# Expert outputs stored in slot order and gathered per token, index copies on GpSimd taken out

## The diff under test

Index copies fall away in both expert stages: GpSimd's loop over tiles is written out, and each gather reads its indices from `idx` where they lie. In the second stage the scatters fall away too: SyncE stores the outputs in slot order, as in the first stage. When all stores have landed, GpSimd gathers the rows per token with 64 indirect DMAs (8 chunks, two experts, 4 tiles of 128 tokens), in place of SyncE's 16 plain loads. The last addition to `x` moves from GpSimd to VectorE.

```diff
@@ SyncE, both stages
-                if k == 0:
-                    def leave(j, u):
-                        ...
-                    return
-                for u in range(3):
-                    sp.wait_ge(f["put"][u], 32 * NR)
-                yt = y_table[0:TOPK * N, :].rearrange("(k c t p) d -> k c p t d", k=TOPK, t=CH // 2, p=P)
-                for c in range(2 * NC):
-                    for kk in range(TOPK):
-                        sp.dma_start(yc(c)[:, kk, :, :], yt[kk, c]).then_inc(f["yc"][c], 16)
+                def leave(j, u):
+                    sp.wait_ge(f["y"], j + 1)
+                    sp.dma_start(y_table.rearrange("(j s p) d -> j p s d", p=P, s=SUB)[bass.ds(j, 1)].rearrange("j p s d -> p (j s) d"),
+                                 ys[:, u, :, :]).then_inc(f["put"][u], 16)
+                with sp.Fori(0, NR) as i:
+                    for u in range(3):
+                        leave(3 * i + u, u)
@@ GpSimd
-                def pick(j, u):
-                    pool.tensor_copy(cur[:, u, :, :]...
-                def gather(j, u):
-                ...
-                def scatter(j, u):
-                    pool.wait_ge(f["y"], j - 5)
-                ...
-                with pool.Fori(3, NR) as i:
-                    for u in range(3):
-                        step(i, u)
-                ...
+                def gather(j):
+                    if later(j, 3):
+                        pool.wait_ge(f["got"][j % 3], 32 * (j // 3))
+                        pool.wait_ge(f["rows_in"], j - 2)
                     for h in range(SUB):
+                        pool.indirect_dma_start(out=xs[:, j % 3, h, :], out_offset=None, in_=xn_table,
+                                                in_offset=Offset(ap=idx[:, j, 0, h:h + 1], axis=0)).then_inc(f["got"][j % 3], 16)
+                for j in range(NJ):
+                    gather(j)
+                if k == 0:
+                    return
+                for u in range(3):
+                    pool.wait_ge(f["put"][u], 16 * NR)
+                for c in range(2 * NC):
+                    for kk in range(TOPK):
+                        for t in range(CH // 2):
+                            tt = c * (CH // 2) + t
+                            pool.indirect_dma_start(out=yc(c)[:, kk, t, :], out_offset=None, in_=y_table[0:NS * P, :],
+                                                    in_offset=Offset(ap=pos_u[:, tt, kk:kk + 1], axis=0)).then_inc(f["yc"][c], 16)
@@ ScalarE
-                    act.wait_ge(f["yc"][c], 32)
+                    act.wait_ge(f["yc"][c], 16 * TOPK * CH // 2)
@@ VectorE
-            dve.memset(idx[:, :, :, :], 0)
...
-                        dve.wait_ge(f["put"][u], (16 if k == 0 else 32) * i)
+                        dve.wait_ge(f["put"][u], 16 * i)
...
-                    dve.wait_ge(f["yc"][c], 32)
+                    dve.wait_ge(f["yc"][c], 16 * TOPK * CH // 2)
+                    dve.wait_ge(f["second"], c + 1)
...
-                    ins.then_inc(f["first"], 1)
+                    st.did(ins)
+                    st.wait()
+                    xt = x[:, c * (CH // 2):(c + 1) * (CH // 2), :]
+                    dve.tensor_tensor(xt, xt, yc(c)[:, 1, :, :], ALU.add).then_inc(f["comb"], 1)
```

More of the change, by code:

```diff
@@ L164, in macaron @@
         used = sb("used", [P, NS], F32)
-        idx = sb("idx", [P, NJ + 6, 2, SUB], U32)
-        cur = sb("cur", [P, 3, 2, SUB], U32)
+        idx = sb("idx", [P, NJ, 2, SUB], U32)
         zero_h = sb("zero_h", [P, P], BF16)
@@ L232, in ffn_sems @@
         def ffn_sems(k):
-            one = ("first", "second", "norm", "high", "split", "tab", "tr", "trc", "lgt", "member", "count", "top", "gate", "slots", "lo",
-                   "hi", "inv", "idx", "rows_in", "xT", "hmm", "gelu", "hs", "ymm", "y", "comb", "cur")
+            one = ("second", "norm", "high", "split", "tab", "tr", "trc", "lgt", "member", "count", "top", "gate", "slots", "lo",
+                   "hi", "inv", "idx", "rows_in", "xT", "hmm", "gelu", "hs", "ymm", "y", "comb")
             f = {name: sem(f"f{k}_{name}") for name in one}
@@ L372, in ffn @@
                                  xn_hl[:, bass.ds(c * CH, CH), :, :].rearrange("p t h d -> p t (h d)")).then_inc(f["tab"], 16)
-                if k == 0:
-                    def leave(j, u):
[L376 to L380, removed]
-                        for u in range(3):
-                            leave(3 * i + u, u)
-                    return
-                for u in range(3):
-                    sp.wait_ge(f["put"][u], 32 * NR)
-                yt = y_table[0:TOPK * N, :].rearrange("(k c t p) d -> k c p t d", k=TOPK, t=CH // 2, p=P)
-                for c in range(2 * NC):
-                    for kk in range(TOPK):
-                        sp.dma_start(yc(c)[:, kk, :, :], yt[kk, c]).then_inc(f["yc"][c], 16)
+                def leave(j, u):
[5 more added lines that the diff above has]
+                        leave(3 * i + u, u)
             ffn(0)
@@ L509, in ffn @@
                 pool.wait_ge(f["tab"], 16 * NC)
-                def pick(j, u):
-                    pool.tensor_copy(cur[:, u, :, :].rearrange("p a b -> p (a b)"),
-                                     idx[:, bass.ds(j, 1), :, :].rearrange("p j a b -> p (j a b)")).then_inc(f["cur"], 1)
-                def gather(j, u):
-                    pool.wait_ge(f["tab"], 16 * NC)
-                    settle(j)
-                    for h in range(SUB):
-                        pool.indirect_dma_start(out=xs[:, u, h, :], out_offset=None, in_=xn_table,
-                                                in_offset=Offset(ap=cur[:, u, 0, h:h + 1], axis=0)).then_inc(f["got"][u], 16)
@@ L551, in ffn @@
-                with pool.Fori(3, NR) as i:
-                    for u in range(3):
-                        step(i, u)
[L554 to L566, removed]
+                def gather(j):
+                    if later(j, 3):
+                        pool.wait_ge(f["got"][j % 3], 32 * (j // 3))
+                        pool.wait_ge(f["rows_in"], j - 2)
+                    for h in range(SUB):
+                        pool.indirect_dma_start(out=xs[:, j % 3, h, :], out_offset=None, in_=xn_table,
+                                                in_offset=Offset(ap=idx[:, j, 0, h:h + 1], axis=0)).then_inc(f["got"][j % 3], 16)
@@ L1271, in ffn @@
                 st.wait()
-                st.did(dve.tensor_tensor(idx[:, 6:NJ + 6, 1, :], used[:, :].rearrange("p (j s) -> p j s", s=SUB),
+                st.did(dve.tensor_tensor(idx[:, :, 1, :], used[:, :].rearrange("p (j s) -> p j s", s=SUB),
                                          rows_i[:, :].rearrange("p (j s) -> p j s", s=SUB), ALU.add))
-                dve.tensor_scalar(idx[:, 0:NJ, 0, :], rows_i[:, :].rearrange("p (j s) -> p j s", s=SUB), N - 1, None,
+                dve.tensor_scalar(idx[:, :, 0, :], rows_i[:, :].rearrange("p (j s) -> p j s", s=SUB), N - 1, None,
                                   ALU.bitwise_and).then_inc(f["idx"], 1)
```

## What the kernel has to compute

```python
S = jax.nn.sigmoid(xt @ Wg)
G, I = jax.lax.top_k(S, TOP_K)
h = jax.nn.gelu(jnp.einsum('nd,edf->enf', xt, W1) + b1[:, None, :])
y = jnp.einsum('enf,efd->end', h, W2) + b2[:, None, :]
combine = jnp.zeros((N, E)).at[jnp.arange(N)[:, None], I].add(G)
out = jnp.einsum('ne,end->nd', combine, y)
...
x = x + 0.5 * _L0_ffn_ref(_layernorm(x), ...)
x = x + _L0_attn_ref(_layernorm(x), ...)
x = x + 0.5 * _L0_ffn_ref(_layernorm(x), ...)
```

## Baseline

| what | us |
|---|---|
| median of 3 runs | 915.87 |
| lowest and highest run | 914.33, 921.86 |
| span of the profiled execution | 937.3 |
| TensorE busy in the span | 628.3 (67%) |
| VectorE busy | 618.2 (66%) |
| ScalarE busy | 363.4 (39%) |
| GpSimd busy | 534.8 (57%) |

### One profiled run, no edit

One profiled execution on the slowest core, in us unless ns is written; L12 is line 12 of the kernel. 1 busy time (PEld: TensorE's weight loads), 2 busy tenths in 40 slices (PEclk: granted clock), 3 DMA queues, 4 the chain that ended last, 5 costly groups with the idle time before them and its releaser, 6 DMA issues. The chain is left out here.

```text
span 937.3 us, 22207 instructions
## 1 busy us (share of the span) xinstructions
PE 628.3 (67%) x6653; PEld 421.7 (45%) x6654; DVE 618.2 (66%) x1428; ACT 363.4 (39%) x768; POOL 534.8 (57%) x968
## 2 busy tenths in 40 slices
PE   1302688898726999999999999622766676656530
PEld 0301566676513455454455544411655465535430
DVE  7988466666637879989998986388444343434336
ACT  2420333444312566666666666420322222222204
POOL 6544777777344455545545333305777777777764
PEclk9999999999966899999999999755788777899865
DMA  7140222222210000001001000000111111111229
GB/s 215 45 135 1 49 59 68 67 67 64 48 45 17 13 19 19 14 19 38 11 11 39 7 2 24 2 22 3 41 40 41 39 39 42 37 41 37 45 62 242
DMA packets 48912, 42.87 MB, mean 46 GB/s; under 512 B 6816, under 2 KB 41920, under 8 KB 48864
## 3 DMA queue, kind: packets, MB, share of 16 engines
q0 software_dynamic: 9536, 19.55, 8.8%
q1 hardware_dynamic: 39328, 22.72, 8.5%
HBM read 25.73 MB, written 16.52 MB: 45 GB/s over the span
## 5 line engine op out<-in xcount | busy, mean ns | idle before, releaser
L951 ACT ACTIVATE hid<-bank,b_c 128x256 f32<-128x256 f32 x312 | 122.5, 475 | 349.6 <-PE bank L805 349.6
L519 POOL DMA_INDIRECT xs<-xn_table,cur x156 | 175.9, 1127 | 90.0 <-POOL cur L512 52.3
L1282 DVE COPY xT<-bank 128x512 f16<-128x512 f16 x78 | 33.1, 425 | 197.2 <-PE bank L792 197.2
L1029 DVE TENSOR_REDUCE q_s<-bank 128x2 f16<-128x512 f32 (+1 forms) x192 | 128.3, 691 | 20.5 <-PE bank L631 9.8
L817 PE MATMUL bank<-w_hl,hid_hl 128*128 x624 | 136.0, 236 | 8.0 <-DVE ys L1298 7.6
L868 ACT ACTIVATE hid<-bank 128x512 f32<-128x512 f32 x192 | 112.6, 594 | 53.4 <-PE bank L619 29.2
L818 PE MATMUL bank<-w_hl,hid_hl 128*128 x624 | 133.3, 235 | 0.0
L819 PE MATMUL bank<-w_hl,hid_hl 128*128 x624 | 132.4, 234 | 0.0
L792 PE MATMUL bank<-ident_h,xs 128*128 128x128 f16 x312 | 33.5, 235 | 107.2 <-DMA xs<-xn_table,cur 106.8
L803 PE MATMUL bank<-xT,w_hl 128*128 128x256 f16 x312 | 92.1, 295 | 13.3 <-issue 5.8
L1291 DVE TENSOR_TENSOR hid_hl<-hid,hid_hl 128x1024 f16<-128x1024 f32 x78 | 95.5, 1225 | 2.7
(11 more groups left out here) (213 smaller groups left out, 1453.8 us busy)
## 6 DMA issues: line engine op xcount, KB each, us to landing
y_table<-ys SPq DMA_DIRECT2D x39, 128.0 KB
xn_table<-xn_hl SPq DMA_DIRECT2D x8, 512.0 KB, 5.5
w_hl<-y_table SPq DMA_DIRECT2D x16, 256.0 KB, 5.2
xs<-xn_table,cur POOLq DMA_INDIRECT x156, 2.7
x<-in_L_attn_x SPq DMA_DIRECT2D x4, 512.0 KB, 5.8
stage<-in_L_ffn_W SPq DMA_DIRECT2D x2, 1024.0 KB, 6.9
out<-x SPq DMA_DIRECT2D x8, 256.0 KB, 3.4
y_table<-ys,cur POOLq DMA_INDIRECT x78
```

Source lines behind the costliest of these rows:

```text
L519: pool.indirect_dma_start(out=xs[:, u, h, :], out_offset=None, in_=xn_table, in_offset=Offset(ap=cur[:, u, 0, h:h + 1], axis=0)).then_inc( ...
L951: ins = act.activation(hid[:, u, ft, :], bank[2 * u + ft // 2][:, (ft % 2) * TILE:(ft % 2 + 1) * TILE], ACT.Gelu_apprx_tanh, bias=b1_c[:, ...
L1029: dve.tensor_reduce(dst, bank[n % 2][:, :].rearrange("p (g k) -> p g k", g=ng), AX.X, ALU.max, negate=True).then_inc(at["max"], 1)
```

## Timing with the edit

Run time went down by 5.6%.

The kernel after takes 866.75 us (median of 4 runs, 865.30 to 869.31) against 915.99 us before (median of 4): a ratio of 0.9443, with a 95% interval of 0.9403 to 0.9483 (the quotient of the two medians alone is 0.9462). The span of its profiled execution is 866.2 us.

A forecast was written before the change was run, and what follows sets the result against it. The prediction took GpSimd to bound both expert stages and TensorE to set the pace afterwards. Savings of 20 and 32 us, together 52 us of the 937 us span or about 51 us of measured time, gave 865 us, between 843 and 888.

The forecast's parts named there:

- 20 us from the first stage: First expert stage: without copies TensorE sets the pace at an estimated 3.5 us a tile, saving 39 x 0.5, about 20 us.
- 32 from the second: Second expert stage to the end of the span: 251 us in place of 283 us, 32 us less.
- The step that failed: First expert stage: GpSimd ends last at 4.0 us a tile; TensorE then sets the pace at an estimated 3.5 us.
- the mechanism: Second expert stage: GpSimd's five instructions take 6.6 us a tile; without copies and scatters TensorE sets the pace, 3.5 us.
- 155 us forecast from the first gather to the last store: Second expert stage: about 17 us to fill a ring, 38 x 3.5 = 133 us of tiles, 5 us for the clock.
- the clock's rise: Second expert stage: 5 us until TensorE's clock has risen.
- 3 us until the store was down: End of the second expert stage: 3 us for the last store to land.
- 81 us for the gathers: After every store is down: 64 gathers per token of 0.96 us with 0.3 us between them, 81 us.
- 12 us for the end: After the gathers per token: 12 us for the last chunk's arithmetic and its store.
- the gathers would lie whole on the path: After the second stage's stores: gathers per token are new on the path, 81 us against some 20 us of plain loads.
- The way to end slower: Second expert stage: TensorE's clock stays at half speed, about 6.5 us a tile, near 965 us; chance of slower 0.05.

## Afterwards

### Why the time was foreseen, and which steps weren't

The main cause of the gain: in the second expert stage of the kernel before, GpSimd had a copy, two gathers and two scatters for each tile, 6.6 us with the gaps between them, where TensorE needs 3.3 us. With the copies alone taken out a tile took 5.2 to 5.4 us, and the kernel 867.65 us; with the scatters gone as well, 3.3 us. Taking off a part of that list is what made the kernel faster. The second stage with all that follows went from 282.8 us to 238.1 us in the profiles, 44.7 of the 50.3 us by which their spans differ.

The two parts of the change are worth about the same, and they don't add up. These are the second stages, from the first gather to the end of the span, and the times as a ratio to the kernel before:

| second stage | copies | us in the trace | ratio of the time (95%) |
|---|---|---|---|
| scatters, as before | in a loop | 282.8 | 1 |
| scatters | written out | 280.2 | 0.9891 (0.9852 to 0.9931) |
| scatters | none | 237.9 | 0.9409 (0.9358 to 0.9460) |
| stores, gathers per token | written out | 239.9 | 0.9501 (0.9394 to 0.9608) |
| stores, gathers per token (the change) | none | 238.1 | 0.9443 (0.9403 to 0.9483) |

(In all rows but the first, the first stage is written out too, and VectorE makes the last addition; the first stage's copies stay out but for the fourth row. Taking them out there alone gives 0.9895.) With scatters GpSimd sets the pace, and the copies cost 41 us in the time (908.99 against 867.65 us) and 42 us in the traces. A part of this may be the place of a wait between the copy and the gather, which no run moved. Without scatters TensorE sets the pace, a copy and two gathers take 3.2 us beside its 3.3, and the copies cost 2 us in the trace (in the times 872.83 against 866.75 us, with intervals of the ratios that overlap). In the other direction, once the copies are gone, the swap of scatters for gathers is worth nothing that the times show: the last store starts 63.4 us sooner, and from there to the end it takes 63.6 us longer. That the loop was written out gave no gain of its own that the times show. Moving the last addition to VectorE was not measured alone: from the start of the last scatter to the end it is 28.7 to 29.4 us in the three traces with the addition on GpSimd, and 26.2 and 26.6 us in the two with it on VectorE, so some 2.5 us.

Point by point:

- The forecast was 865 us and the time 866.75 us, but two errors in the sum cancelled. It had 20 us from the first stage and 32 from the second; the traces have 3 and 45, and 2 more between the stages, which that part also varies by.
- The step that failed is the one on the first stage: that GpSimd ends last there, at 4.0 us a tile against an estimated 3.5 after. It was read from an execution in which most of that stage's copies began under VectorE's subtraction; they took 0.60 us in the mean and the gathers 1.13 us, against 0.22 and 1.02 us in the usual execution. In the second profile of the same kernel the stage ran at 3.33 us a tile with TensorE busy for 57 of 60 us, and took 150.3 us; with the change it takes 150.0. What the first stage gave is 3 us at its start. Changed alone it brought about 1% in the time (914.29 us, a ratio of 0.9895), of which the trace shows those 3 us; where the rest lies stays open. A profiled span 21 us above the median of the times was the sign that this was not the usual execution.
- On the second stage the mechanism was right: GpSimd's list set the pace, and TensorE takes over. The terms were near: 155 us forecast from the first gather to the last store, with the clock's rise, and 147.9 measured, since a tile takes 3.33 and not 3.5 us; 3 us until the store was down, and 2.5 measured; 81 us for the gathers, and 79.6 measured (778.5 to 858.1); 12 us for the end, and 8 measured.
- That the gathers would lie whole on the path was right: with plain loads in their place, and the permutation to tokens left out, the kernel took 801.15 us, 65.6 us less.
- That copies and scatters were both priced as one gain hid that either alone gives nearly all of it. The forecast neither claimed nor excluded this.
- The way to end slower, TensorE's clock staying at half speed in the second stage, did not come: the granted clock was 0.62 in the first 22 us of the stage and 1.00 in the 100 us from 650.

### What to carry to other kernels

When one engine's list per tile is twice as long as that of the engine meant to set the pace, two cuts to the list don't add up: measure each alone, since the second may buy nothing, or only move its cost to the end. Here the cheapest cut, reading the indices where they lie, gave nearly the whole gain (867.65 us with the scatters kept, against 866.75), and the gathers that replaced the scatters still stand at the end with 80 us in which TensorE is idle. And before a stage's pace is taken from a profile, hold the profiled span against the times: 937 us against 916 us was one stage running at another pace.

### What the runs showed of the hardware

A copy of 128 x 4 words on GpSimd took 0.19 to 0.20 us by itself, but waited for VectorE: when it started during the subtraction of two tiles in SBUF (1.23 us) or the cast from 32 to 16 bits (0.68 to 0.75 us), its end came 0.02 to 0.06 us after theirs, in all 79 such copies of the two profiles of the kernel before. The Trainium skill says the same in "SBUF — State Buffer", section "Who interferes with whom": a VectorE instruction with two SBUF inputs, or one in a mode that uses both ports, contends with a GpSimd instruction that reads SBUF, and the later one is blocked until the first is done. The traces agree with the blocking; that it is the port was not tested. In the execution with 24 of 36 copies of the first stage under the subtraction that stage took 172.3 us, with one of 36 there 150.3. The longer copies and gathers (0.60 and 1.13 us in the mean, against 0.22 and 1.02) are of the size of that difference, an estimated 39 x 0.6 = 23 us; what set the one order or the other was not tested. The gathers depended on VectorE as well: in the expert stages of the kernel after they took 1.09 to 1.20 us when they began under the cast, and 0.95 to 0.96 us under the subtraction.

An indirect DMA of 128 rows mostly occupied GpSimd for 0.94 to 1.10 us and kept 0.30 us between itself and the next, whether it gathered or scattered, while a gather landed 2.5 us (per token, kernel after) to 2.7 us (token rows, kernel before) after its issue. After a copy whose end is waited for, the next one started 0.75 to 0.90 us later in the middle of a stage (mostly 0.83 to 0.89 us in a loop, 0.76 to 0.83 us written out), but only 0.27 or 0.28 us later where no other wait stood between the copy and the wait for its end (first three tiles, written out, and trailing scatters). The Trainium skill, "Perfetto Trace Analysis", section "DMA Instruction — SWDGE (GPSIMD)", says that the end of such an instruction in the profile is the writing of the last descriptor and not the end of the transfer; some 0.95 us on GpSimd beside 2.5 us to landing for the gathers per token agrees.
